# The last tile's down product one place earlier, and stores of four tiles on SyncE's and ScalarE's queues

## What was changed

Two things change. In the list of steps, `down` of tile 7 moves in front of `up` of tile 6. And tiles 4 and 5 are stored by register rows as tiles 6 and 7 are: SyncE's queue takes all four seats of tile 4 and two seats of tile 5, ScalarE's queue the other two seats of tile 5. SyncE loads ten row numbers instead of four, ScalarE six instead of four. Pool scatters tiles 0 to 3 only.

```diff
+SYNC_SEATS = {4: (0, 1, 2, 3), 5: (0, 1), 6: (0, 1), 7: (0, 1)}
+ACT_SEATS = {5: (2, 3), 6: (2, 3), 7: (2, 3)}
...
-        ("finish", 3, 4), ("turn", 2, 7), ("up", 3, 5), ("down", 3, 6), ("close", 3, 5), ("up", 3, 6),
-        ("finish", 3, 5), ("close", 3, 6), ("down", 3, 7), ("finish", 3, 6), ("up", 3, 7), ("close", 3, 7),
+        ("finish", 3, 4), ("turn", 2, 7), ("up", 3, 5), ("down", 3, 6), ("close", 3, 5), ("down", 3, 7),
+        ("finish", 3, 5), ("up", 3, 6), ("close", 3, 6), ("up", 3, 7), ("finish", 3, 6), ("close", 3, 7),
         ("finish", 3, 7),
...
             sp.wait_ge(rows_in_ready, 1)
-            row = {(c, j): load_row(sp, c, j) for c in LAST for j in range(0, 2)}
-            for c in LAST:
+            sp.wait_ge(rest_rows_ready, 1)
+            row = {(c, j): load_row(sp, c, j) for c in SYNC_SEATS for j in SYNC_SEATS[c]}
+            for c in SYNC_SEATS:
                 sp.wait_ge(out_ready, c + 1)
-                for j in range(0, 2):
+                for j in SYNC_SEATS[c]:
                     store(sp, c, j, row[c, j])
-            sp.wait_ge(last_done, 16 * WB * len(LAST))
+            sp.wait_ge(last_done, 16 * WB * len(SYNC_SEATS))
...
-                if c in LAST:
+                if c in ACT_SEATS:
                     act.wait_ge(out_ready, c + 1)
-                    for j in range(2, WB):
+                    for j in ACT_SEATS[c]:
                         store(act, c, j, row[c, j])
...
-                if phase == 2 and j < 4:
+                seats = [(c, seat) for c in ACT_SEATS for seat in ACT_SEATS[c]]
+                if phase == 2 and j < len(seats):
                     if j == 0:
                         act.wait_ge(rows_in_ready, 1)
-                    row[LAST[j // 2], 2 + j % 2] = load_row(act, LAST[j // 2], 2 + j % 2)
+                        act.wait_ge(rest_rows_ready, 1)
+                    row[seats[j]] = load_row(act, *seats[j])
...
-                if c in LAST:
+                if c in SYNC_SEATS:
                     return
                 column = row_column(c)
                 pool.wait_ge(out_ready, c + 1)
```

More of the change, by code:

```diff
@@ L1547, in _ @@
             for k in range(YSLOTS):
-                pool.wait_ge(out_done[k], 16 * sum(c not in LAST for c in range(k, WIN, YSLOTS)))
+                pool.wait_ge(out_done[k], 16 * sum(c not in SYNC_SEATS for c in range(k, WIN, YSLOTS)))
 def kernel(**inputs):
```

## The computation

```python
def adapter(role, x, W_down, b_down, W_up, b_up, g, b):
    h = gelu(einsum('bsh,bhk->bsk', x, W_down[role]) + b_down[role][:, None, :])
    y = x + einsum('bsk,bkh->bsh', h, W_up[role]) + b_up[role][:, None, :]
    mean = y.mean(-1, keepdims=True)
    var = ((y - mean) ** 2).mean(-1, keepdims=True)
    return (y - mean) * rsqrt(var + 1e-5) * g[role][:, None, :] + b[role][:, None, :]

x = adapter(role, x, *L0)       # W_down 256x128, W_up 128x256
x = sequence_mlp(x, *L1)
x = adapter(role, x, *L2)
x = adapter(role, x, *L3)
```

## Baseline

| what | value |
|---|---|
| time, median of 3 runs | 197.14 us (196.89 to 197.19) |
| span of the profiled execution | 196.6 us |
| TensorE busy | 184.1 us (94%) |
| VectorE busy | 114.4 us (58%) |
| ScalarE busy | 80.7 us (41%) |
| Pool busy | 44.2 us (22%) |

### Profiler output for the unedited kernel

The page is one execution under the profiler, slowest core; times in us unless marked ns, Lnnn a source line. Parts: engine busy times, 40 slices in busy tenths (PEclk is TensorE's granted clock), DMA queues, the critical chain, the costliest instruction groups (busy, mean ns, idle before and its releaser), DMA issues.

```text
span 196.6 us, 3109 instructions
## 1 busy us (share of the span) xinstructions
PE 184.1 (94%) x1031; PEld 157.7 (80%) x1031; DVE 114.4 (58%) x283; ACT 80.7 (41%) x164; POOL 44.2 (22%) x74
## 2 busy tenths in 40 slices
PE   7877999989999999999999999999999999999960
PEld 7755878878988888778888888888888989999840
DVE  2994998989648807983193522041442146569972
ACT  0733656544698405672045543003546242222420
POOL 8472848200000006000140000000110012234552
PEclk9999999999999999999999999999999999999995
DMA  3687389996300230330000060000100005433002
GB/s 110 224 243 242 97 259 294 245 312 187 107 3 8 100 107 0 107 110 0 0 0 3 0 196 18 0 0 3 55 0 0 3 0 141 125 85 107 28 27 80
DMA packets 18585, 17.82 MB, mean 91 GB/s; under 512 B 2049, under 2 KB 16970, under 8 KB 18570
## 3 DMA queue, kind: packets, MB, share of 16 engines
q1 hardware_dynamic: 16720, 14.60, 24.3%
q0 software_dynamic: 1024, 2.37, 4.5%
q10 hardware_dynamic: 826, 0.67, 1.1%
HBM read 16.58 MB, written 1.05 MB: 90 GB/s over the span
## 4 chain that ended last, share of the span: by engine, by line
PE 79%; DVE 8%; DMA 5%; issue 3%; ACT 2%; POOL 1%; ACTq 0%; DVEq 0%; POOLq 0%
PE bank L636 20%; PE bank L638 19%; PE bank L637 19%; PE bank L748 5%; PE bank L764 5%; DMA stage<-in_L_cond_Wq 2%; PE bank L741 2%; PE bank L815 2%; PE bank L804 2%; DMA x_tok<-in_x,from_row_i 2%; PE bank L774 1%; DVE yA L1321 1%; PE bank L743 1%; DMA out<-yB,from_row_i 1%; DVE cms_l L1423 1%
## 5 line engine op out<-in xcount | busy, mean ns | idle before, releaser
L1402 DVE TENSOR_TENSOR g_l<-g_full,g_h 128x512 fp32r<-128x512 f32 x32 | 21.8, 690 | 36.1 <-ACT g_h L1028 36.0
L1025 ACT ACTIVATE g_full<-bank,vecs 128x512 f32<-128x512 f32 x32 | 22.1, 691 | 43.5 <-PE bank L638 39.9
L1514 POOL TENSOR_TENSOR mvA<-mvA,power 128x1 f32<-128x1 f32 x16 | 9.4, 589 | 72.0 <-DVE mvA L1257 72.0
L1028 ACT ACTIVATE g_h<-bank,vecs 128x512 fp32r<-128x512 f32 x32 | 22.0, 686 | 0.0
L1541 POOL TENSOR_TENSOR x1T<-x1T,cms_full 128x512 f32<-128x512 f32 x4 | 6.0, 1497 | 57.4 <-DVE cms_full L1417 57.3
L636 PE MATMUL bank<-g_h,mw_h 128*128 128x256 f32 (+1 forms) x48 | 16.0, 334 | 0.0
L638 PE MATMUL bank<-g_h,mw_l 128*128 128x256 f32 (+1 forms) x48 | 15.3, 318 | 0.0
L637 PE MATMUL bank<-g_l,mw_h 128*128 128x256 f32 (+1 forms) x48 | 15.3, 318 | 0.0
L636 PE MATMUL bank<-ao_h,mw_h 128*128 128x512 f32 x32 | 13.1, 411 | 0.0
L636 PE MATMUL bank<-ao_h,cw_h 128*128 128x512 f32 x32 | 12.8, 400 | 0.1
L638 PE MATMUL bank<-ao_h,mw_l 128*128 128x512 f32 x32 | 12.5, 391 | 0.0
(11 more groups left out here) (265 smaller groups left out, 442.8 us busy)
## 6 DMA issues: line engine op xcount, KB each, us to landing
stage<-in_L_cond_mW SPq DMA_DIRECT2D x6, 512.0 KB
stage<-in_L_cond_cW SPq DMA_DIRECT2D x4, 512.0 KB
wdA<-in_L_cond_W_down SPq DMA_DIRECT2D x14, 128.0 KB
wuA<-in_L_cond_W_up SPq DMA_DIRECT2D x14, 128.0 KB
wdB<-in_L_cond_W_down SPq DMA_DIRECT2D x12, 128.0 KB, 2.5
wuB<-in_L_cond_W_up SPq DMA_DIRECT2D x12, 128.0 KB, 2.8
wd_last<-in_L_cond_W_down SPq DMA_DIRECT2D x4, 128.0 KB, 2.3
wu_last<-in_L_cond_W_up SPq DMA_DIRECT2D x4, 128.0 KB, 2.5
```

The source lines that it names most:

```text
L1025: act.activation(g_full[n % 2][:, 0:width], bank[b][:, 0:width], ACT.Gelu, bias=bias)
L1028: act.activation(g[0][:, j, 0:width], bank[b][:, 0:width], ACT.Gelu, bias=bias).then_inc(g_high, 1)
L1402: dve.tensor_tensor(g[1][:, j, 0:width], g_full[n % 2][:, 0:width], g[0][:, j, 0:width].bitcast(F32), ALU.subtract).then_inc(g_ready, 1)
L1514: pool.tensor_tensor(mv[:, k, 2:3], mv[:, k, 1:2], power[:, :], ALU.pow).then_inc(done, 1)
```

## Timing with the edit

The kernel now needs 0.84% less time.

The changed kernel took 195.79 us (median of 18 runs) where the kernel before took 197.16 us beside it (18 runs). The ratio of the two is 0.9916, with a 95% interval of 0.9893 to 0.994: 0.8% faster, or 1.4 us by the medians.

What follows compares the result with a forecast made beforehand. A chain through VectorE and Pool bounds the kernel's end; tile 5's finish 1.2 us earlier, then about 3.3 us of VectorE work plus gaps, saves 0.8 to 1.0 us: 196.25 us, range 195.7 to 197.0 (8 in 10).

Steps and rivals of the forecast that it cites:

- The main cause: Tail, Pool: scatters of tiles 4 and 5 delay the powers; without them tile 5's finish starts 1.2 us earlier, near 188.7.
- VectorE's work from there to tile 7's finish: VectorE, tiles 6 and 7: statistics, close and finish, about 3.3 us plus a few gaps near 0.1.
- nothing changes behind the last finish: Kernel end: still two stores per queue, the last issued 0.7 us after the finish and landing in 1.6 us.
- what the moved down product is for: Tail, TensorE: keeps VectorE fed; without it tile 7's product waits 0.46 us for a gelu; costs at most 0.1.
- The feared way to slower: SyncE's ten loads and six extra stores back up, tile 7's stores issue 1.2 us late: 197.6 us; slower given 0.09.

## Looking back

### Why the prediction had the cause right and the gain too small

**The main cause, as forecast.** Pool computes each tile's reciprocal deviation (its power) and, before the change, also issued the scatters of tiles 4 and 5, all in the list's order. A tile's finish, VectorE's last operation on it, waits for the power, and the power stood behind a scatter. Without the scatters tile 5's finish started 1.22 us earlier against the start of tile 4's statistics (3.13 us behind it instead of 4.35; the forecast was 1.2), and tile 7's finish, VectorE's last operation of all, 1.04 us earlier (6.50 us behind it instead of 7.54). With the whole change but tile 4 back on Pool, VectorE stood idle for 1.31 us before the finish of tile 5, for Pool, and the time was 0.9993 of that of the kernel before, the same within the interval; with tile 5 back on Pool it was 1.0007. Both scatters have to go for the gain of 0.8%.

**The terms of the sum that failed.** The forecast was a saving of 0.8 to 1.0 us and 196.25 us, with a range from 195.7. The measured ratio, 0.9916, times 197.14 us is 195.5 us, just below it; the saving is 1.4 us by the medians. Tile 5's finish was right within 0.02 us. VectorE's work from there to tile 7's finish was counted at 3.5 us and took 3.37: the durations that the forecast lists add up to 3.16 us, where it wrote 3.3, and the gaps came to 0.21 us, as it allowed for them. And the forecast held that nothing changes behind the last finish, where the time from its end to the end of the span fell from 3.02 to 2.75 us.

Most of that last term, 0.27 us, is Pool again. Before the change, Pool had to wait until tile 5's scatter had landed, then ran its closing `DRAIN` of 1.94 us and was through 0.2 us after SyncE; without the scatter it was through 1.3 us ahead of SyncE. The kernel with the new order alone fits this: its tile 5 scatter ends 1.80 us ahead of the start of the last finish instead of 0.73, its Pool was through 1.2 us ahead of SyncE, and it has 2.76 us behind the last finish. This part rests on one profile of the kernel before. With it 1.31 us are found, 1.04 in the chain and 0.27 behind it, of the 1.37 us between the medians.

**The step of the mechanism that failed: what the moved down product is for.** The forecast held that it keeps VectorE fed, and that without it tile 7's product would wait 0.46 us for a gelu; it counted ScalarE's two stores of tile 5 only as time on a queue. But ScalarE walks through the list in order too. In the old order tile 5's store stands ahead of tile 7's gelu, and a store waits for VectorE's finish. With the new stores in the old order ScalarE computed nothing for 3.01 us (0.90 of them went into issuing the two stores), tile 7's statistics waited 1.79 us, and the kernel was 0.5% slower than before. With the old order and all of tile 5's stores on SyncE's queue, which has nothing to compute, it was 0.35% faster than before. So the order's main work in this change is to bring the gelu in front of a store that ScalarE has to wait for; feeding VectorE earlier is worth another 0.37 us from tile 4's statistics to tile 7's finish (with tile 5 all on SyncE's queue, 6.86 us in the old order and 6.49 us in the new), which did not show in the time. The Trainium skill has this rule: in "PSUM — Partial Sum Buffer", under "Engine vs sequencer instructions", the queues of ScalarE, VectorE and GpSimd are "strict FIFO". The trace agrees: the gelu's product had been done for 1.5 us when it started, behind the store.

**Neither half does it.** The order by itself was 0.5% slower as well, because it puts tile 6's power behind tile 5's scatter on Pool: tile 6's finish waited 0.73 us for it, and tile 7's finish came 0.93 us later against tile 4's statistics than in the kernel before. Two halves that cost 0.5% each make a whole that gains 0.8%.

**The feared way to slower.** The forecast's case against was that SyncE's ten loads and six additional stores would back up. They did not: the last store started 0.65 us after the end of the last finish, before the change 0.72 us. A queue did back up when, in the whole change, SyncE's queue took all of tile 5 and ScalarE's queue three of tile 6's stores: ScalarE's queue issued until 1.54 us after the last finish, with the change as it is until 1.05 us.

### What to carry to other kernels

When a wait or a DMA issue is moved to another engine's queue, look for what that engine still has to compute behind it in its order: a store that waits for a result belongs behind the last computation that others need, or on an engine that computes nothing. Two changes that each lose alone can win together, so a reorder and the move that needs it should be timed as a pair. A DMA issued late has a second price: before the change Pool could not close until its last scatter had landed, and its closing ended the program. And two profiles are best compared from a mark just ahead of the change: here 1.2 of the 2.5 us between the spans arose 170 us earlier.

### What the runs showed of the hardware

A late gelu costs more than its wait. With the new stores in the old order TensorE had stood idle for 1.89 us; the granted clock, 1.00 up to 190.0 us, was 0.52 in the next 1.3 us, and tile 7's up product took 1.22 us. With tile 5's stores on SyncE's queue it stood idle 0.46 us, the granted clock stayed at 1.00 and the same product took 0.70 us. The gelu came 1.44 us later in the first of the two kernels (5.52 and 4.08 us after the start of tile 4's statistics), and tile 7's finish 1.89 us later. The Trainium skill describes two clock levels, 1.2 and 2.4 GHz, with the lower one for an idle engine ("TensorE: Matmul & The Clock Gate", "What's actually happening"); the trace agrees on the levels.

An indirect scatter of 128 rows held Pool for 1.8 to 1.9 us in all in the kernel before, 0.74 us of issue and then 1.04 us (tile 4) or 1.17 us (tile 5) of work, while a store of 32 rows by a register took SyncE's queue about 0.32 us and ScalarE's 0.36 us in the changed kernel.

Pool's closing `DRAIN` took 1.86 to 2.40 us in the eight profiles, SyncE's 0.01 us, ScalarE's 0.15 us and VectorE's 0.50 us.
